# Casts, copies out of PSUM and scalings move from VectorE and GpSimd to ScalarE in a state-space kernel

### What does this kernel compute?

```
mean, var of x per token;  xh = (x - mean) / sqrt(var + 1e-5)          # outer layer norm
xn = layernorm(xh) * ln_w + ln_b                                       # second, inner layer norm
dtr, B, C = split(xn @ w_xproj)                                        # 64, 64 and 64 columns
delta = softplus(dtr @ w_dt + b_dt)
step over tokens:  h = exp(delta * A) * h + (delta * xn) (x) B;  y = h . C   # 256 channels x 64 states
x = x + (y + xh * Dp) @ w_out
s = layernorm(x) @ Win + bin;  h = relu(s * W1 + b1);  g = sum_h(h * W2) + b2
out = x + g @ Wout + bout
x: (32, 512, 256) float32
```

### What does the change do?

ScalarE takes over: u = 1 + e and u - 1 of the softplus, the first two casts of each of the three splits (delta, dx, B), the second normalisation x_hat, the scalings into xd and xn, the copies of dt, C, x1 and g out of PSUM and the placing of C into its columns (four operations per tile). VectorE keeps the scans and the statistics, and takes the subtractions of B's split and the first subtraction of dx's, read from PSUM. GpSimd keeps the subtractions of the delta split, the last of dx's, and the softplus sums. The two powers of a tile's normalisations become one on two columns, with a reciprocal on VectorE. The two pairs of transposes of a tile become one group, xn_t gets two buffers, and slots shift. B is written a step later in SyncE's order.

```
-    STATS_X, NORM_X, TURN_LN, SCALE_XD, TURN_HAT, SCALE_XN = 0, 2, 4, 4, 7, 7
-    PROJECT_DT_B, COPY_DT_B, PROJECT_C, COPY_C, SUM_DT, TAKE_T = 11, 11, 13, 13, 15, 15
-
-    EXP_T, LN_U, RECIP_U, TURN_DX_FIRST, TURN_DX, DX_COPY = 0, 2, 3, 4, 8, 9
-    HAT_ON_POOL = 0
+    STATS_X, NORM_X, MAKE_HAT, TURN_X, SCALE_X = 0, 2, 5, 7, 8
+    PROJECT_DT_B, B_REST, B_MIDDLE, B_LAST, PROJECT_C, SUM_DT, TAKE_T = 12, 11, 13, 12, 14, 15, 15
+
+    EXP_T, SUM_U, LN_U, RECIP_U, TURN_DX_FIRST, TURN_DX = 0, 1, 2, 3, 4, 9
+    DX_REST, DX_MIDDLE, DELTA_FIRST, DELTA_MIDDLE = 8, 12, 8, 11
     FIRST_INPUTS = (3, 3, 4, 5, 7, 9, 11, 12)
 
-    Y_TURN, PLACE_C = 2, 3
+    Y_TURN, PLACE_C = 2, 4
     MIX, ADD_X = (14, 15), 14
 
 
     LAST_Y_PARTS, LAST_Y_SUM = 2, (8, 11)
     LAST_Y, LAST_MIX, LAST_TILE = 4, 6, {7: (0, 1), 8: (2, 3), 10: (4, 5)}
 
-    TURN_X1, COPY_X1, SUM_S, HIDDEN = 2, 3, 5, (5, 6, 7, 8)
-    SUM_G, BIAS_G, SUM_F, ADD_X1 = (9, 10), 10, 12, 12
+    TURN_X1, COPY_X1, SUM_S, HIDDEN = 4, 4, 5, (5, 6, 7, 8)
+    SUM_G, BIAS_G, SUM_F, ADD_X1 = (9, 10), 10, 12, 11
...
+        def delta_without_first(eng, st):
+
+            eng.wait_ge(*st.of(delta_cast, OLD, 1))
             eng.wait_ge(*st.of(softplus_steps, OLD))
-            eng.wait_ge(*st.of(delta_written, OLD - 1))
-            split(eng, st, sp_t[:, :, :], [delta_parts[:, a, :, :] for a in range(3)], delta_split)
-
-        def split_b(eng, st, copies=None):
-
-            eng.wait_ge(*st.of(proj_copied, OLD, copies))
-            eng.wait_ge(*st.of(b_written, OLD - 1))
-            split(eng, st, b_tok[:, :], [b_parts[:, a, 0, 0:NS] for a in range(3)], b_split)
-            eng.wait_ge(*st.of(b_split, OLD, 4))
-            eng.tensor_copy(b_parts[:, :, 1, NS:2 * NS], b_parts[:, :, 0, 0:NS]).then_inc(b_split.handle, 1)
-
-        def split_dx(eng, st):
-
-            eng.wait_ge(*st.of(dx_copied, OLD))
-            eng.wait_ge(*st.of(dx_written, OLD - 1))
-            split(eng, st, dx_tok[:, :, :], [dx_parts[:, :, a, :] for a in range(3)], dx_split)
+            eng.tensor_tensor(sp_t[:, :, :], sp_t[:, :, :], delta_parts[:, 0, :, :], ALU.subtract)\
+               .then_inc(delta_rest.handle, 1)
+
+        def delta_without_middle(eng, st):
+
+            eng.wait_ge(*st.of(delta_cast, OLD, 2))
+            eng.wait_ge(*st.of(delta_rest, OLD, 1))
+            eng.tensor_tensor(delta_parts[:, 2, :, :], sp_t[:, :, :], delta_parts[:, 1, :, :], ALU.subtract)\
+               .then_inc(delta_rest.handle, 1)
+
+        def dx_without_middle(eng, st):
+
+            eng.wait_ge(*st.of(dx_cast, OLD, 2))
+            eng.wait_ge(*st.of(dx_rest, OLD))
+            eng.tensor_tensor(dx_parts[:, :, 2, :], dx_tok[:, :, :], dx_parts[:, :, 1, :], ALU.subtract)\
+               .then_inc(dx_last.handle, 1)
+
+        def first_of_all(st):
+
+            return st.r + OLD == 0
+
+        def dx_slot(st):
+
+            return TURN_DX_FIRST if first_of_all(st) else TURN_DX
+
+        def dx_in_psum():
+
+            return proj_ps[:, 0:D].rearrange("p (h g q) -> p h q g", h=H2, g=G)
+
...
+                        if slot == SUM_U and is_tile(r + LEAD - 1):
+                            act.wait_ge(*st.of(e_made, LEAD - 1))
+                            act.activation(sp_u[:, :, :], sp_e[:, :, :], ACT.Identity, bias=1.0)\
+                               .then_inc(u_made.handle, 1)
+                            act.wait_ge(*st.of(u_made, LEAD - 1, 1))
+                            act.activation(sp_c[:, :, :], sp_u[:, :, :], ACT.Identity, bias=minus_one[:, :])\
+                               .then_inc(u_made.handle, 1)
...
+            def place_c(st, k):
+
+                if not is_chunk(2 * st.r + k):
+                    return
+                act.wait_ge(c_zeroed.handle, 1)
+                act.wait_ge(*st.of(y_summed, 0, k - 1))
+                act.wait_ge(*st.of(proj_copied, 0))
+                for h in range(H2):
+                    rows = slice(h * NS, (h + 1) * NS)
+                    dst = c_cols[rows, k, :, :].rearrange("p (g q) c -> p g (q c)", g=G)
+                    act.activation(dst[:, :, h:h + 34 * (QT - 1) + 1:34],
+                                   c_t[rows, st.r % C_RING, k * TC:(k + 1) * TC].rearrange("p (q g) -> p g q", g=G),
+                                   ACT.Copy).then_inc(c_placed.handle, 1)
+
+            def prepare(st, slot):
+
+                if is_tile(st.r + OLD):
+                    if slot == (dx_slot(st) + 1 if first_of_all(st) else DELTA_FIRST):
+                        act.wait_ge(*st.of(softplus_steps, OLD, 4))
+                        act.wait_ge(*st.of(delta_written, OLD - 1))
+                        act.activation(delta_parts[:, 0, :, :], sp_t[:, :, :], ACT.Copy).then_inc(delta_cast.handle, 1)
+                    if slot == (dx_slot(st) + 2 if first_of_all(st) else DELTA_MIDDLE):
+                        act.wait_ge(*st.of(delta_rest, OLD, 1))
+                        act.activation(delta_parts[:, 1, :, :], sp_t[:, :, :], ACT.Copy).then_inc(delta_cast.handle, 1)
+                    if slot == dx_slot(st):
+                        act.wait_ge(*st.of(dx_turned, OLD))
+                        act.wait_ge(*st.of(dx_written, OLD - 1))
+                        act.activation(by_row_groups(dx_parts[:, :, 0, :]), dx_in_psum(), ACT.Copy)\
+                           .then_inc(dx_cast.handle, 1)
+                    if slot == (dx_slot(st) + 1 if first_of_all(st) else DX_MIDDLE):
+                        act.wait_ge(*st.of(dx_rest, OLD))
+                        act.activation(dx_parts[:, :, 1, :], dx_tok[:, :, :], ACT.Copy).then_inc(dx_cast.handle, 1)
+                if not is_tile(st.r + LEAD):
+                    return
+                if slot == MAKE_HAT:
+                    act.wait_ge(*st.of(normed, LEAD))
+                    act.wait_ge(*st.of(x_turned, LEAD - 1))
+                    act.activation(x_hat[:, :], x_ln[:, :], ACT.Copy, scale=rstd[:, 1, 1:2])\
+                       .then_inc(hat_made.handle, 1)
+                if slot == SCALE_X:
+                    act.wait_ge(*st.of(x_turned, LEAD))
+                    act.wait_ge(*st.of(softplus_steps, LEAD - 2))
+                    act.wait_ge(*st.of(z_made, -1, 0))
+                    for h in range(H2):
+                        act.activation(xd_t[:, (st.r + LEAD) % RING, h, :], tr_ps[:, h * P:(h + 1) * P],
+                                       ACT.Copy, scale=by_half[:, 2, h:h + 1]).then_inc(x_scaled.handle, 1)
+                    for h in range(H2):
+                        act.activation(xn_t[:, (st.r + LEAD) % 2, h, :], tr_ps[:, (2 + h) * P:(3 + h) * P],
+                                       ACT.Identity, bias=by_half[:, 1, h:h + 1], scale=by_half[:, 0, h:h + 1])\
+                           .then_inc(x_scaled.handle, 1)
+                if slot == PROJECT_DT_B:
+                    act.wait_ge(*st.of(projected, LEAD, 1))
+                    act.activation(dtr_t[0:RANK, :], proj_ps[0:RANK, 0:P], ACT.Copy).then_inc(proj_copied.handle, 1)
+                    act.wait_ge(*st.of(b_written, LEAD - 1))
+                    act.wait_ge(a_written.handle, 16 * H2)
+                    act.activation(both_blocks(0), b_in_psum().unsqueeze(1).broadcast_to([P, H2, NS]), ACT.Copy)\
+                       .then_inc(b_cast.handle, 1)
+                if slot == B_MIDDLE:
+                    act.wait_ge(*st.of(b_rest, LEAD))
+                    act.activation(both_blocks(1), b_tok[:, :].unsqueeze(1).broadcast_to([P, H2, NS]), ACT.Copy)\
+                       .then_inc(b_cast.handle, 1)
+                if slot == PROJECT_C:
+                    act.wait_ge(*st.of(projected, LEAD))
+                    act.wait_ge(*st.of(c_placed, LEAD - C_RING))
+                    act.activation(c_t[:, (st.r + LEAD) % C_RING, :], proj_ps[:, 2 * P:3 * P], ACT.Copy)\
+                       .then_inc(proj_copied.handle, 1)
+
+            def feed_forward(st, slot):
+
+                if not is_tile(st.r - 2):
+                    return
+                post = post_of(st, -2)
+                if slot == COPY_X1:
+                    act.wait_ge(*st.of(x1_turned, -2))
+                    act.activation(x1_t[:, :, :], post[:, 0:D].rearrange("p (h t) -> p h t", h=H2), ACT.Copy)\
+                       .then_inc(x1_copied.handle, 1)
+                if slot == BIAS_G:
+                    act.wait_ge(*st.of(g_summed, -2))
+                    act.activation(g_t[:, :], post[:, 2 * P:3 * P], ACT.Identity, bias=g_bias[:, 0:1])\
+                       .then_inc(g_made.handle, 1)
+                if slot not in HIDDEN:
                     return
...
-                if is_tile(r + OLD) and slot == (TURN_DX_FIRST + 1 if r + OLD == 0 else DX_COPY):
-                    dve.wait_ge(*st.of(dx_turned, OLD))
-                    dve.wait_ge(*st.of(dx_split, OLD - 1))
-                    dve.tensor_copy(dx_tok[:, :, :].rearrange("p h (q g) -> p h q g", g=G),
```

(126 more changed lines are left out.)

115 lines of the change are left out of this document (34 added, 81 removed).

### What did one profiled run look like?

The page is one execution under the profiler, slowest core; times in us unless marked ns, Lnnn a source line. Parts: engine busy times, 40 slices in busy tenths (PEclk is TensorE's granted clock), DMA queues, the critical chain, the costliest instruction groups (busy, mean ns, idle before and its releaser), DMA issues.

```text
span 834.1 us, 17006 instructions; the slowest of 8 cores (831.7 to 834.1 us)
## 1 busy us (share of the span) xinstructions
PE 674.1 (81%) x6592; PEld 353.0 (42%) x6592; DVE 763.5 (92%) x771; ACT 589.4 (71%) x722; POOL 662.1 (79%) x468
## 2 busy tenths in 40 slices
PE   0366978789798979879797888979897888889896
PEld 0232534445354534435353444535444444444454
DVE  8649999999999999999999999999999999999991
ACT  0057676777777878777877787777787778787922
POOL 6439999898989989898998989899998989821210
PEclk9996899999999999999999999999999999999996
DMA  2232112122212121222212122221212122221000
GB/s 65 75 84 75 50 52 76 35 67 48 73 46 56 55 70 59 55 72 48 65 44 71 51 63 70 48 62 47 65 50 71 57 50 69 52 63 45 22 15 13
DMA packets 72145, 47.01 MB, mean 56 GB/s; under 512 B 56057, under 2 KB 62522, under 8 KB 71994
## 3 DMA queue, kind: packets, MB, share of 16 engines
q1 hardware_dynamic: 72066, 45.93, 19.8%
HBM read 34.18 MB, written 11.73 MB: 55 GB/s over the span
## 4 chain that ended last, share of the span: by engine, by line
POOL 71%; issue 8%; DVE 7%; PE 5%; ACT 3%; DMA 1%; SPq 1%; POOLq 0%; ACTq 0%; DVEq 0%
POOL rstd L1050 6%; DVE state L868 5%; POOL dx_tok L374 4%; POOL sp_c L354 4%; POOL sp_c L363 4%; POOL x_ln L333 4%; POOL sp_t L366 4%; POOL sp_t L374 4%; POOL sp_e L368 4%; POOL sp_c L361 4%; POOL dx_parts_sb L376 4%; POOL dx_parts_sb L372 3%; POOL sp_u L347 3%; POOL b_parts_sb L378 3%; POOL delta_parts_sb L376 3%
## 5 line engine op out<-in xcount | busy, mean ns | idle before, releaser
L868 DVE TENSOR_TENSOR_SCAN state<-decay,state 128x1040 f32<-128x1040 f32 x256 | 616.8, 2434 | 11.5 <-issue 4.9
L746 ACT ACTIVATE state<-input_ps 128x1024 f32<-128x1024 f32 x252 | 279.5, 1109 | 91.1 <-PE input_ps L570 89.2
L758 ACT ACTIVATE decay<-exponent_ps 128x1024 f32<-128x1024 f32 x252 | 259.9, 1031 | 63.9 <-PE exponent_ps L557 61.4
L609 PE MATMUL y_ps<-state,c_cols 128*32 128x128 f32 x3968 | 281.8, 411 | 14.8 <-DVE y_tok L887 13.2
L557 PE MATMUL exponent_ps<-delta_rows,a_rows 128*128 128x256 bf16 x1008 | 159.6, 283 | 34.0 <-ACT decay L758 23.6
L609 PEld LDWEIGHTS y_ps<-state,c_cols 128*32 128x32 f32 x3968 | 125.5, 120 | 101.6 <-issue 70.7
L570 PE MATMUL input_ps<-dx_rows,b_rows 128*128 128x512 bf16 x504 | 160.3, 401 | 2.2 <-ACT state L746 1.8
L557 PEld LDWEIGHTS exponent_ps<-delta_rows,a_rows 128*128 128x128 bf16 x1008 | 94.3, 102 | 93.0 <-ACT decay L758 49.9
L1050 POOL TENSOR_TENSOR rstd<-rstd,minus_half 128x1 f32<-128x1 f32 x48 | 57.9, 1206 | 48.0 <-DVE rstd L999 23.1
L1046 POOL COPY state<-state 128x64 f32<-128x64 f32 x56 | 21.1, 377 | 74.9 <-DVE state L868 74.9
L570 PEld LDWEIGHTS input_ps<-dx_rows,b_rows 128*128 128x128 bf16 x504 | 29.5, 99 | 110.9 <-issue 91.5
(11 more groups left out here) (143 smaller groups left out, 808.2 us busy)
## 6 DMA issues: line engine op xcount, KB each, us to landing
b_rows<-b_parts SPq DMA_DIRECT2D x128, 72.0 KB
dx_rows<-dx_parts SPq DMA_DIRECT2D x128, 72.0 KB
delta_rows<-delta_parts SPq DMA_DIRECT2D x256, 36.0 KB
b_parts<-b_parts_sb SPq DMA_DIRECT2D x64, 48.0 KB, 2.0
dx_parts<-dx_parts_sb SPq DMA_DIRECT2D x64, 48.0 KB, 2.0
delta_parts<-delta_parts_sb SPq DMA_DIRECT2D x32, 96.0 KB, 2.4
x_in<-in_x SPq DMA_DIRECT2D x16, 128.0 KB, 2.2
x_res<-in_x SPq DMA_DIRECT2D x16, 128.0 KB, 2.2
```

What stands on the lines that cost most here:

```text
L609: last = mm(y_ps[32 * g:32 * g + 32, 0:P], c_cols[:, kp, t, :], state[:, kp, :, 1 + G * (2 * s + n) + g], start=(s == 0 and n == 0), stop= ...
L746: act.activation(state[:, (k + 1) % 2, :, 1 + 2 * G * s:1 + 2 * G * (s + 1)], filled[:, :].rearrange("p (t d) -> p d t", t=2 * G), ACT.Cop ...
L758: act.activation(decay[:, s % 4, :, 1:W], exponent_of(st, k, s)[:, :].rearrange("p (d t) -> p d t", t=TC), ACT.Exp).then_inc(decay_made.ha ...
L868: dve.tensor_tensor_scan(stretch, decay[:, s % 4, :, :].rearrange("p d t -> p (d t)"), stretch, 0.0, ALU.mult, ALU.add).then_inc(scanned.h ...
```

### How fast was the old version?

| | before |
|---|---|
| time, median of 3 runs | 837.89 us (837.35 to 837.96) |
| the profiled execution's own time | 835.96 us |
| its span | 834.1 us |
| busy: TensorE, VectorE, ScalarE, GpSimd | 674.1, 763.5, 589.4, 662.1 us |
| VectorE's scans | 616.8 us, 256 of mean 2434 ns |
| GpSimd, mean ns: sp_u L347, sp_c L352, x_hat L339 | 2472, 1094, 1213 |
| GpSimd, mean ns: b split, the five operations of L372 to L391 | 369, 435, 506, 2078, 1872 |
| GpSimd, mean ns: casts of delta and of dx | 532, 2063 and 2021, 2182 |
| VectorE, mean ns: xd_t L963 (2 per tile), x1 copy L1008, g_t L1012 | 331, 425, 323 |
| VectorE, mean ns: copies dtr L975, c L983, b L976, dx L931 | 283, 266, 206, 397 |

### What did the forecast say?

The prediction took VectorE as pacer before and ScalarE after: 43.5 us of work plus 1.6 us of waits make a 45.1 us step, 1.8 less, 26 us over some 15 steps, giving 812 us, range 793 to 845.

### Did it help?

New time over old: 0.9567, so faster.

The kernel after takes 801.6 us (median of 4 runs, 800.98 to 802.05) beside 837.92 us for the kernel before on the same chip: ratio 0.9567, with a 95% interval of 0.955 to 0.9583, so 36 us less. The profiled execution's span is 799.7 us.

A forecast was written before the change was run, and what follows sets the result against it.

The forecast's parts named there:

- VectorE is the pacer, and 4.6 us less work on it pays: Steady part: VectorE, busy 263.92 of 275 us, sets the pace; losing 4.6 us, it falls to about 41 us a step.
- GpSimd loses 18 us a step and stops mattering: Steady steps: B's split, four casts, u, x_hat and a power leave GpSimd, about 18 us a step.
- ScalarE becomes the pacer: Steady steps after the change: ScalarE, with 43.5 us of work a step, sets the pace in place of VectorE.
- ScalarE's load rises by 8 us a step, to 43.5: Steady steps: the operations moved to ScalarE add some 8 us, from 35.5 to 43.5 us a step.
- ScalarE's waits for input_ps mostly vanish, and 1.6 us of idle time is left: Ahead of ScalarE's input_ps copies: the present 91.1 us of waits mostly vanish, leaving 1.6 us of waits a step.
- A step of 45.1 us, 26 us in all, 812 us: Steady steps: 45.1 us each, 1.8 less than now; over some 15 steps 26 us, so 812 us for the kernel.
- The slower side: ScalarE, in order, keeps 5 us idle a step: step 48.5 us, kernel about 863 us; chance of slower 0.21.

The follow-up runs named there:

- VectorE's part of the change alone: Kernel before, with ScalarE making xd, xn (two buffers), the PSUM copies of dt, B, C, x1, g and C's placing; GpSimd's work unchanged: 839.55 us.
- GpSimd's part alone: Kernel after, with xd, xn, copies of dt, C, x1, g and C's placing back on VectorE; ScalarE keeps u, u - 1, x_hat, casts: 832.21 us.

### Why was the prediction right on the time and wrong on the cause?

**The main cause.** Two limits stood side by side in the kernel before, and the change lifts both. One was VectorE, busy for 264 of 275 us. The other was the length of GpSimd's work in order, its softplus above all: the softplus of a tile must be through before TensorE may turn dx, half a step after it begins, and TensorE, which works in order, fills nothing for the scans while it waits. Right behind it, and again behind the splits of B and delta, GpSimd copies the last state columns of one chunk to where the next chunk's scans begin, and VectorE has to wait for these copies. With VectorE's part of the change alone the kernel took 839.55 us, with GpSimd's part alone 832.21 us, and with both 801.6 us, where the kernel before takes 837.9 us. With VectorE's part and only the three operations u, u - 1 and x_hat taken off GpSimd it took 819.08 us, while taking B's split, which comes behind the softplus and the turn of dx, off GpSimd instead gave 851.05 us. The place of the work in GpSimd's order decides what its removal is worth, and not GpSimd's busy time alone: taking B's split off left GpSimd busy for 204.5 of 275 us instead of 252.7 and won nothing, taking the three operations off left it busy for 247.6 and won 20 us. One reserve stays: with B's split on ScalarE and VectorE, VectorE also waited 25.6 us for the cast of B from 200 to 700 us, which is a cost of that kernel's own.

The wait at dx and the wait for the copies both belong to GpSimd's limit, and no run separates them. From 125 to 700 us, TensorE's wait at dx was 19.9 us with VectorE's part alone, 25.4 us with B's split gone too, and 1.4 us with the three operations gone instead. VectorE's waits for the copied state columns in these three kernels were, in this order (total, times, longest):

```profile
DVE state L926 <- POOL state L1059: 26.0, 16, 2.3
DVE state L934 <- POOL state L1072: 18.6, 8, 2.3
DVE state L939 <- POOL state L1067: 4.9, 5, 2.3
```

With VectorE's part alone, in the step around 400 us, it was the copy behind the splits of B and delta that came late; with B's split gone, it was the one right behind the softplus:

```profile
427.97 0.30 POOL L1059 COPY state<-state 128x64 f32<-128x64 f32 x1
428.37 2.77 DVE L926 TENSOR_TENSOR_SCAN state<-decay,state 128x1040 f32<-128x1040 f32 x1 [1.10 <-POOL state L1059]
...
425.63 0.30 POOL L1072 COPY state<-state 128x64 f32<-128x64 f32 x1
426.07 5.02 DVE L934 TENSOR_TENSOR_SCAN state<-decay,state 128x1040 f32<-128x1040 f32 x2 [2.33 <-POOL state L1072]
```

GpSimd's instructions of one step in the kernel before, from the first of the softplus to the product that TensorE turns, in order of time (start, duration):

```profile
397.69 2.59 POOL L347 TENSOR_SCALAR sp_u<-sp_e 128x256 f32<-128x256 f32 x1
400.25 2.10 POOL L1050 TENSOR_TENSOR rstd<-rstd,minus_half 128x1 f32<-128x1 f32 x1
402.34 0.86 POOL L352 TENSOR_SCALAR sp_c<-sp_u 128x256 f32<-128x256 f32 x1
403.28 2.72 POOL L354 TENSOR_TENSOR sp_c<-sp_c,sp_e 128x256 f32<-128x256 f32 x1
405.97 0.56 POOL L1050 TENSOR_TENSOR rstd<-rstd,minus_half 128x1 f32<-128x1 f32 x1
406.71 0.94 POOL L339 TENSOR_SCALAR x_hat<-x_ln,rstd 128x256 f32<-128x256 f32 x1 [0.18 <-POOL rstd L1050]
407.61 2.28 POOL L361 TENSOR_TENSOR sp_c<-sp_c,sp_r 128x256 f32<-128x256 f32 x1
409.96 2.65 POOL L363 TENSOR_TENSOR sp_c<-sp_ln,sp_c 128x256 f32<-128x256 f32 x1
412.70 2.63 POOL L366 TENSOR_TENSOR sp_t<-sp_t,sp_c 128x256 f32<-128x256 f32 x1
415.40 2.62 POOL L368 TENSOR_TENSOR sp_e<-sp_t,xn_t 128x256 f32<-128x256 f32 x1
```

And of one step in the kernel after:

```profile
434.08 2.28 POOL L349 TENSOR_TENSOR sp_c<-sp_c,sp_e 128x256 f32<-128x256 f32 x1
436.50 2.77 POOL L356 TENSOR_TENSOR sp_c<-sp_c,sp_r 128x256 f32<-128x256 f32 x1
439.34 2.63 POOL L358 TENSOR_TENSOR sp_c<-sp_ln,sp_c 128x256 f32<-128x256 f32 x1
442.05 2.63 POOL L361 TENSOR_TENSOR sp_t<-sp_t,sp_c 128x256 f32<-128x256 f32 x1
444.76 2.63 POOL L363 TENSOR_TENSOR sp_e<-sp_t,xn_t 128x256 f32<-128x256 f32 x1
```

This stretch takes 20.3 us before (397.69 to 418.02) and 13.3 us after (434.08 to 447.39), or 15.6 us with the one power that stands right ahead of it now. TensorE's waits before, from 200 to 700 us (total, times, longest):

```profile
PE proj_ps L685 <- POOL sp_e L368: 17.9, 10, 2.3
```

This row is gone in the kernel after. In the kernel before it looked harmless, because VectorE idled only 11.5 us ahead of its scans: the scans were late anyway. With VectorE relieved that became 87.3 us of idle time, of which 30.5 us ended with a copied state column, 36.7 with an exponential and 12.0 with a copy of input_ps.

**Point by point.**

- *VectorE is the pacer, and 4.6 us less work on it pays.* This was the step that failed. VectorE's work came out as forecast (41 us a step forecast, 41.5 measured), but by itself the relief won nothing. The profile of the kernel before had shown the other limit, and the prediction went by the busy shares. The chain of work that ended last, by engine:

```profile
POOL 71%; issue 8%; DVE 7%; PE 5%; ACT 3%; DMA 1%; SPq 1%; POOLq 0%; ACTq 0%; DVEq 0%
```

- *GpSimd loses 18 us a step and stops mattering.* It was right that it stops, and the loss measured 15.2 us (42.9 to 27.7). But the prediction took this for a by-product and gave it no part in the sum, where it was the condition for the gain. The Trainium skill (Perfetto Trace Analysis, Identifying the Most-Contended Engine) says to optimise the engine with the highest occupancy first; here that was VectorE, and its relief alone left the time at 839.55 us, so the rule followed by itself wins nothing in this kernel.
- *ScalarE becomes the pacer.* This held for the most part: with work added to the kernel after, 15.0 us of added busy time on ScalarE cost 10.5 us, 12.7 us of added work on VectorE cost 2.5 us.
- *ScalarE's load rises by 8 us a step, to 43.5.* The durations do add up to about 8 us, but its busy time rose from 35.5 to only 40.5 us a step, because neighbouring ScalarE instructions overlap: over the whole kernel their durations add up to 644.4 us before and 785.0 us after, its busy time to 589.4 and 673.4 us. In the rows of ScalarE in the kernel after

```profile
403.83 0.49 ACT L832 ACTIVATE delta_parts_sb<-sp_t 128x256 bf16<-128x256 f32 x1
404.12 0.71 ACT L856 ACTIVATE xd_t<-tr_ps,per_row_sb 128x128 f32<-128x128 f32 x2
404.62 0.91 ACT L859 ACTIVATE xn_t<-tr_ps,per_row_sb 128x128 f32<-128x128 f32 x2
```

  the cast lasts 0.49 us and the next operation starts 0.29 us after the cast's start. An operation added to such a row costs the distance between starts, not its duration. The Trainium skill (ScalarE: Activation LUTs, What ACT_TABLE_LOAD costs) states an overlap of about 93 ns for such neighbours; the 0.20 us here are about twice that.
- *ScalarE's waits for input_ps mostly vanish, and 1.6 us of idle time is left.* They did not: the idle time ahead of these copies fell from 91.1 to 55.8 us, and what vanished is the idle time ahead of the exponentials, 63.9 to 4.5 us. ScalarE is idle for 3.9 us a step.
- *A step of 45.1 us, 26 us in all, 812 us.* The step is 44.4 us: 3.0 us less of busy time on ScalarE than forecast, and 2.3 us more of idle time. These two errors partly cancel, so that the step came out this near is in part luck. The steps gave 39.5 us, and 801.6 us lie inside the forecast range of 793 to 845.
- *The start was left out of the sum,* and it lost 6.4 us: TensorE gets the first dx rows at 51.43 us instead of 49.26, since SyncE now writes the next tile's B ahead of their load, and from there to the first scan it takes 16.7 instead of 12.6 us, with the casts and scalings that ScalarE now makes among the first copies into state. The scalings are not most of it: with them back on VectorE it still takes 16.1 us. The rest was not run apart.
- *The slower side,* a ScalarE that stands still in order for 5 us a step, so that a step takes 48.5 us, did not come, but not because ScalarE is fed in time: its 3.9 us of idle time lie nearer to these 5 us than to the 1.6 us of the forecast. It is the busy time, 40.5 instead of 43.5 us, that kept the step short.

### What carries over to other kernels?

When two engines are both above 90% busy, ask of each whether it is full of work or holds a chain with a deadline; take the chain that ended last as the second witness beside the busy shares, and expect that relieving one of the two alone may win nothing. The second witness can mislead as well: in the kernel after, that chain is 42% VectorE and 22% ScalarE, yet added work cost more on ScalarE than on VectorE. In such an order of work, list the points at which another engine waits, and shorten the stretch ahead of the point that is late: what taking off B's split freed on GpSimd turned into waiting (from 29.6 to 132.6 us in 575). When work goes to ScalarE, add the distances between the starts of neighbouring instructions, not their durations.

### What did the runs show of the hardware?

A GpSimd operation that meets a scan can last about as long as the scan. The same subtraction for dx of 128x256 takes 0.67 us in the start of the kernel before, when no scan runs, and has a median of 2742 ns over the kernel (min/median/max ns, first and last start):

```profile
57.45 0.67 POOL L374 TENSOR_TENSOR dx_tok<-dx_tok,dx_parts_sb 128x256 f32<-128x256 f32 x1
...
L374 POOL TENSOR_TENSOR dx_tok<-dx_tok,dx_parts_sb x15: 669/2742/2770, 57.5 to 718.7; 128x256 f32<-128x256 f32 x15
```

So GpSimd's chain is counted largely in scans of 2.3 us rather than in its own work: an operation taken out of it can be worth a scan, as sp_u at 2.59 us, or less where it starts between two scans, as sp_c at 0.86 and x_hat at 0.94 us. The Trainium skill (SBUF — State Buffer, Who interferes with whom) says that a VectorE instruction with two SBUF inputs contends with a GpSimd instruction that reads SBUF, and calls the sharing of their port pair an exclusive lock; the trace agrees, with 0.67 against 2.74 us. GpSimd can hold VectorE too: in the start of the kernel after, VectorE's normalisation takes 10.43 us, while GpSimd clears two buffers from 5.88 to 16.25 us; in the kernel before, ahead of these clears, the same normalisation takes 0.41 us, and another operation of its shape 10.36 us while the clears run there, from 6.72 to 17.09 us:

```profile
5.36 0.41 DVE L952 TENSOR_SCALAR x_ln<-x_in,moments,rstd 128x256 f32<-128x256 f32 x1 [0.75 <-POOL rstd L1050]
...
5.97 10.43 DVE L1036 TENSOR_SCALAR x_ln<-x_in,moments,rstd 128x256 f32<-128x256 f32 x1 [0.91 <-POOL rstd L1134]
```
